# Four graph layers on eight cores: gated stages over whole graphs of 512 nodes in place of halves of 256, and another start

## The chip, the cores and the metric

One Trainium2 chip, all 8 cores, the same program on each. A core holds 2 of the 16 graphs; nothing is exchanged between cores. The metric is the device time of the slowest core in microseconds (us). Each core has a matmul engine (TensorE, PE in the profile; its weight loads are PEld), VectorE (DVE), ScalarE (ACT), GpSimd (POOL), a queue engine (SyncE, SP) and 16 DMA engines.

## What is computed

Each graph has 512 nodes with 128 features (`x[g]` is 512 x 128, D = 128), and all share the adjacency `adj` (512 x 512). Four layers follow each other, each with a residual and a row norm. The first is a gated network of five steps, where almost all of the change lies:

```python
def step(h, _):
    m_in = jnp.einsum('nm,bmd->bnd', in_matrix, h)      # in_matrix = out_matrix = adj
    m_out = jnp.einsum('nm,bmd->bnd', out_matrix, h)
    av = jnp.concatenate([m_in, m_out], axis=-1)
    u3 = h @ u3_w.T + u3_b
    z = jax.nn.sigmoid(av @ w3_w.T + w3_b + u3)
    r = jax.nn.sigmoid(av @ w4_w.T + w4_b + u3)
    hv = jnp.tanh(av @ w5_w.T + w5_b + (r * h @ u5_w.T + u5_b))
    h = (1.0 - z) * h + z * hv
    return (h, None)
...
x = _layernorm(x + _L0_gnn_ref(...5 steps...), axis=-1)   # gated steps
x = _layernorm(x + _L1_gnn_ref(x, adj, W, a_src, a_dst), axis=-1)   # attention over masked edges, elu
x = _layernorm(x + _L2_gnn_ref(x, adj, adj, weight_1), axis=-1)     # adj^k x, k = 0..3, times weights
x = _layernorm(x + _L3_gnn_ref(x, a, adj, adj), axis=-1)            # edge scores, column softmax, sigmoid
```

## The kernel before, in words

Each engine has a list of stages, written out by hand, and runs it strictly in that order; a stage waits on semaphores for its inputs and raises one at its end. Arguments of a gated stage are (graph g, step, half a) and, for messages, the part of the sum over nodes. So the tables of numbers set the order of all work.

A gated step of one graph, per half of 256 nodes:

- **messages** (`message_high`, `message_low`; matmul lines L298, L300, L256): adjacency times state. Both are split into a high and a low part of type fp32r, and three products are added: state high by adjacency high, state high by adjacency low, state low by adjacency high. That is 4 node tiles x 3 = 12 matmuls with a moving operand of 128x256.
- `taken_high` (ACT, L570) and `taken_low` (DVE, L768) copy the messages out of the PSUM bank as `mT_hi` and `mT_lo`.
- **gates** (`high_mm` L252 and L253, `low_mm` L256): `state_part` (weights u3), `r_high` and `r_low` (w4), `candidate_part` (w5) and `z_sum` (w34, added to the same sum after r was read), 3 matmuls each. `candidate_state` (L364) is one plain fp32 matmul, which shows as two instructions.
- `r_tanh` L620, `z_tanh` L625, `candidate_tanh` L630 on ACT; `reset` L892, `keep_old` L898, `update_fresh` L904, `update` L911 on DVE give the new state `hT`.
- `to_natural` (L373) turns `hT` back with 4 transposes per graph; `natural_high` (ACT) and `natural_low` (DVE) split it into `hN_hi` and `hN_lo` for the next messages, `state_high` and `state_low` split `hT`.

In `bank<-adjT_hi,hN_hi` the trace names the bank that is written and the two operands. The two graphs alternate on every engine; graph 1 lags by about one step. The end of graph 0's gated layer (`x1_turn` L380, `near_row` L387, `project` L397, then scores, probabilities and `attend` L413) runs between graph 1's steps 3 and 4. `x2_turn` (L422) opens the third layer (`weigh` L437, `lift` L448), and the last layer ends with `gather` (L477). `keep_warm` (L268) are matmuls whose result nobody reads.

**The start.** SP issues, in this order: x of graph 0, four adjacency pieces (`adjT`, 256 KB each: half a, two node tiles each), the gate weights, x of graph 1, the rest. PE turns x of graph 0 (L318), multiplies two plain fp32 tiles of the first piece (L287), does 7 unused products (`warm_up`, L262), and then waits for the split adjacency. `weight_sums` (L817), `w4_parts`, `w5_parts` and `w34_parts` on DVE prepare the gate weights after the first `taken_low`.

Of the kernel before, what the change touches and what calls it, by code (L numbers as in the profile page):

```python
# [30 lines left out]

def build(nc, x_nat, adj_nat, adj_tr, keep_pack, late_pack, temp_pack, w_gat, out):
    _, G, NT, D = x_nat.shape
# [6 lines left out]
    with ExitStack() as ctx:  # L40
# [110 lines left out]
        def turned_nodes(g, a):
            return turned_in(g, a).rearrange("p (t d) -> p t d", t=HT)
# [71 lines left out]
        def _(sp):  # L224
            sp.dma_start(x_all[:, 0:1], x_nat[:, 0:1]).then_inc(x_loaded[0], 16)
            sp.dma_start(adjT[:, 0, 0:HT, :], adj_tr[:, 0, 0:HT, :]).then_inc(adjT_loaded[0], 16)
            sp.dma_start(adjT[:, 0, HT:NT, :], adj_tr[:, 0, HT:NT, :]).then_inc(adjT_loaded[1], 16)
            sp.dma_start(adjT[:, 1, 0:HT, :], adj_tr[:, 1, 0:HT, :]).then_inc(adjT_loaded[2], 16)
            sp.dma_start(adjT[:, 1, HT:NT, :], adj_tr[:, 1, HT:NT, :]).then_inc(adjT_loaded[3], 16)
            gates_end, end = TEMP["w3T"][1], TEMP["cheb"][1]  # L230
            sp.dma_start(temp[:, 0:gates_end], temp_pack[:, 0:gates_end]).then_inc(gates_loaded, 16)
            sp.dma_start(x_all[:, 1:2], x_nat[:, 1:2]).then_inc(x_loaded[1], 16)
# [13 lines left out]
        def _(pe):  # L246
# [23 lines left out]
            def fold():  # L270
# [993 lines left out]
```

## Time and profile before

| | |
|---|---|
| runs, us | 157.79, 175.81, 157.47; median 157.79 |
| the profiled execution | 157.05 us |
| its span (slowest core, core 6) | 155.3 us; the cores lie between 152.1 and 155.3 |
| outside the span | 1.75 us |
| mean granted TensorE clock | 0.990 to 0.995 |
| instructions | 3159 |

Times in the rows are microseconds from the start of core 6's span, if no other core is named. A row of the time line gives start, duration, engine, line and operation; in brackets stands the idle time of the engine before it and who ended it. A matmul's duration contains the way through the array, so that neighbours overlap: what one costs on the engine is the distance of the starts. In the chain of waits each piece is listed with what it adds.

### The profile page before, as it was taken

The page shows a single profiled execution, that of the slowest core. Times are in us where ns is not written, and L with a number is a line of the kernel's source. Part 1 is how long each engine was busy: PE and PEld are TensorE (multiplying, and loading weights), DVE is VectorE, ACT ScalarE, POOL GpSimd, SP SyncE. Part 2 cuts the span into 40 slices and gives each one's busy share as a digit, 9 for nine tenths or more (in the row PEclk, how much of TensorE's full clock was granted, in tenths as well). Part 3 has the DMA queues.
Part 4 walks back from the last instruction along what each step waited for, and adds up shares of the span by engine and source line. Part 5 has one row for each costly group of instructions (what it writes and reads, how often), then busy time and mean ns, then how long its engine had stood idle before and what let it go on. Part 6 is the DMA issues. An engine that isn't in the chain of part 4 may idle for free.

```text
span 155.3 us, 3159 instructions; the slowest of 8 cores (152.1 to 155.3 us)
## 1 busy us (share of the span) xinstructions
PE 138.4 (89%) x1102; PEld 132.7 (85%) x1102; DVE 117.5 (76%) x452; ACT 90.1 (58%) x219; POOL 13.1 (8%) x23
## 2 busy tenths in 40 slices
PE   0289999999999999999999997899999999979930
PEld 0179999999999999999879894799999999979920
DVE  0256899898788938999999999882944386649993
ACT  3172687455877455782879944697321296448610
POOL 0000000000000000001100014000122200310052
PEclk9999999999999999999999999999999999999997
DMA  3899200000000000000000000000000000000002
GB/s 74 154 330 308 114 4 2 2 0 4 0 0 4 0 0 0 0 6 0 0 0 4 0 0 2 4 0 2 0 4 0 0 0 4 2 0 4 0 34 101
DMA packets 2319, 4.53 MB, mean 29 GB/s; under 512 B 256, under 2 KB 1152, under 8 KB 2176
## 3 DMA queue, kind: packets, MB, share of 16 engines
q1 hardware_dynamic: 2160, 4.13, 9.0%
q10 hardware_dynamic: 144, 0.20, 0.6%
q8 instruction: 9, 0.15, 0.4%
q14 instruction: 6, 0.05, 0.1%
HBM read 3.81 MB, written 0.52 MB: 28 GB/s over the span
## 4 chain that ended last, share of the span: by engine, by line
PE 71%; DVE 15%; DMA 5%; ACT 2%; issue 2%; POOL 1%; POOLq 1%; SPq 0%; DVEq 0%; ACTq 0%
PE bank L448 14%; PE bank L256 12%; PE bank L298 6%; PE bank L300 6%; PE bank L252 6%; PE bank L253 6%; PE bank L437 5%; PE bank L364 5%; DMA adjT<-adj_tr 5%; DVE stats L938 3%; PE bank L373 2%; PE bank L413 2%; PE bank L262 2%; DVE scores L1059 2%; DVE x_all L960 1%
## 5 line engine op out<-in xcount | busy, mean ns | idle before, releaser
L448 PE MATMUL bank<-lifted,adjT 128*128 128x130 f32 x192 | 23.4, 275 | 0.0
L1196 POOL TENSOR_TENSOR rstd<-var_eps,minus_half 128x2 f32<-128x2 f32 x16 | 11.7, 734 | 134.4 <-DVE var_eps L954 118.5
L448 PEld LDWEIGHTS bank<-lifted,adjT 128*128 128x128 f32 x192 | 22.4, 191 | 0.0
L298 PE MATMUL bank<-adjT_hi,hN_hi 128*128 128x256 f32 x78 | 21.9, 306 | 0.3 <-ACT hN_hi L570 0.3
L300 PE MATMUL bank<-adjT_lo,hN_hi 128*128 128x256 f32 x78 | 20.1, 283 | 0.0
L252 PE MATMUL bank<-mT_hi,w_hi 128*128 128x256 f32 x60 | 19.2, 321 | 0.0
L253 PE MATMUL bank<-mT_hi,w_lo 128*128 128x256 f32 x60 | 16.9, 282 | 0.0
L256 PE MATMUL bank<-mT_lo,w_hi 128*128 128x256 f32 x60 | 16.9, 284 | 0.0
L298 PEld LDWEIGHTS bank<-adjT_hi,hN_hi 128*128 128x128 f32 x78 | 15.0, 192 | 0.7 <-ACT hN_hi L570 0.5
L300 PEld LDWEIGHTS bank<-adjT_lo,hN_hi 128*128 128x128 f32 x78 | 14.9, 191 | 0.2
L256 PE MATMUL bank<-adjT_hi,hN_lo 128*128 128x256 f32 x78 | 14.8, 286 | 0.0
L570 ACT ACTIVATE mT_hi<-bank 128x256 fp32r<-128x256 f32 x20 | 7.5, 380 | 11.2 <-PE bank L256 11.1
L620 ACT ACTIVATE work<-bank,bias_r 128x256 f32<-128x256 f32 x20 | 9.2, 472 | 5.6 <-PE bank L256 5.5
L364 PE MATMUL bank<-work,u5h 128*128 128x256 f32 x40 | 12.0, 382 | 0.0
L252 PEld LDWEIGHTS bank<-mT_hi,w_hi 128*128 128x128 f32 x60 | 11.4, 191 | 0.4 <-DVE w_lo L768 0.2
L256 PEld LDWEIGHTS bank<-adjT_hi,hN_lo 128*128 128x128 f32 x78 | 11.7, 191 | 0.1
L253 PEld LDWEIGHTS bank<-mT_hi,w_lo 128*128 128x128 f32 x60 | 11.4, 191 | 0.2
L256 PEld LDWEIGHTS bank<-mT_lo,w_hi 128*128 128x128 f32 x60 | 11.3, 190 | 0.0
L630 ACT ACTIVATE work<-bank,bias_h 128x256 f32<-128x256 f32 x20 | 9.4, 477 | 2.8 <-PE bank L364 2.8
L625 ACT ACTIVATE work<-bank,bias_z 128x256 f32<-128x256 f32 x20 | 9.4, 473 | 1.7 <-PE bank L256 1.5
L892 DVE SCALAR_TENSOR_TENSOR work<-work,hT 128x256 f32<-128x256 f32 x20 | 8.2, 422 | 2.7 <-ACT work L620 2.5
L904 DVE SCALAR_TENSOR_TENSOR work<-work 128x256 f32<-128x256 f32 x20 | 8.4, 422 | 1.9 <-ACT work L625 0.9
(147 smaller groups left out, 331.7 us busy)
## 6 DMA issues: line engine op xcount, KB each, us to landing
adjT<-adj_tr SPq DMA_DIRECT2D x4, 256.0 KB, 8.2
mask<-adj_nat SPq DMA_DIRECT2D x1, 1024.0 KB, 10.8
x_all<-x_nat SPq DMA_DIRECT2D x2, 256.0 KB, 6.7
out<-x_all SPq DMA_DIRECT2D x4, 128.0 KB, 1.9
temp<-temp_pack SPq DMA_DIRECT2D x1, 448.0 KB, 9.1
temp<-temp_pack SPq DMA_DIRECT2D x1, 384.0 KB, 8.9
keep<-keep_pack ACTq DMA_DIRECT2D x1, 194.5 KB, 5.6
late<-late_pack SPq DMA_DIRECT2D x1, 66.0 KB, 8.1
```

The source lines that it names most:

```text
L252: mm(psum, w_hi, mv_hi, start=start, stop=False, skip_group_check=True)
L253: return mm(psum, w_lo, mv_hi, start=False, stop=False, skip_group_check=True)
L256: return mm(psum, w_hi, mv_lo, start=False, stop=stop, skip_group_check=True)
L298: mm(messages_in(g, a), hN_hi[g][:, j, :], adjT_hi[:, a, j, :], start=(j == 0), stop=False, skip_group_check=True)
L300: mm(messages_in(g, a), hN_hi[g][:, j, :], adjT_lo[:, a, j, :], start=False, stop=False, skip_group_check=True)
L364: mm(candidate_in(g, a), u5h[:, :], rh[g][:, half(a)], start=False, stop=True, skip_group_check=True).then_inc(candidate_ready[g], 1)
L448: last = mm(cheb_rows(g, power, b)[:, t, :], adjT[:, b, j, tile(t)], lifted[g][:, nth, j, :], start=False, stop=(j == NT - 1), skip_group_ ...
L620: nc.scalar.activation(tr[g][:, half(a)], gates_in(g, a), ACT.Tanh, bias=bias_r[:, :], scale=0.5 / 2**step).then_inc(tr_ready[g], 1)
L625: nc.scalar.activation(tz[g][:, half(a)], gates_in(g, a), ACT.Tanh, bias=bias_z[:, :], scale=0.5 / 2**step).then_inc(tz_ready[g], 1)
L630: nc.scalar.activation(th[g][:, half(a)], candidate_in(g, a), ACT.Tanh, bias=bias_h[:, :], scale=1 / 2**step).then_inc(th_ready[g], 1)
L904: stt(fresh[g][:, half(a)], tz[g][:, half(a)], 1.0, th[g][:, half(a)], ALU.add, ALU.mult).then_inc(fresh_ready[g], 1)
L1196: tt(rstd[i][g][:, tiles], var_eps[i][g][:, tiles], minus_half[:, tiles], ALU.pow).then_inc(rstd_ready[g], 1)
```

## The change

1. **Width.** All gated stages lose the argument for the half; each takes one PSUM bank of 512 columns. A matmul of 128x256 twice becomes one of 128x512, and so do the copies, tanhs and updates on ACT and DVE. A message stage keeps its part (two node tiles), the low products come in one stage of four. `to_natural` stays at 4 transposes.
2. **First message.** Graph 0's first message is four plain fp32 matmuls of 128x512 (`message_tile`), one for each adjacency tile as it lands; `hN_hi` and `hN_lo` of graph 0 are not made for step 0. Graph 1's first message still uses the split parts.
3. **Start.** 9 unused products stand ahead of everything on PE and 8 behind the first transposes; ACT's function load comes first. `x_nat` and `adj_tr` lie so in memory that each load is one contiguous block: the adjacency pieces are now node tiles of 512 columns, 256 KB as before, issued in the same place.
4. **Order.** All three tables are new. On DVE the gate weights stand ahead of `taken_low` of graph 0. In the last layer `pair_means`, `pair_sums` and `pair_row` of graph 1 stand ahead of graph 0's `gather`, 14 of the unused products come after the last `gather` (before they stood ahead of graph 1's first), and ACT's `sigmoid` of graph 0 stands ahead of graph 1's first `edge_exp`.

```diff
-            sp.dma_start(x_all[:, 0:1], x_nat[:, 0:1]).then_inc(x_loaded[0], 16)
-            sp.dma_start(adjT[:, 0, 0:HT, :], adj_tr[:, 0, 0:HT, :]).then_inc(adjT_loaded[0], 16)
...
+            sp.dma_start(x_all[:, 0], x_nat[0]).then_inc(x_loaded[0], 16)
+            for j in range(NT):
+                sp.dma_start(adjT[:, j], adj_tr[j]).then_inc(adjT_loaded[j], 16)
...
+            def message_tile(j):
+
+                if j == 0:
+                    pe.wait_ge(x_loaded[0], 16)
+                pe.wait_ge(adjT_loaded[j], 16)
+                last = mm(messages_in(0), x_all[:, 0, j, :], adjT[:, j, :], start=(j == 0), stop=(j == NT - 1),
+                          skip_group_check=True)
+                if j == NT - 1:
+                    last.then_inc(m_ready[0], 1)
+
+            def message_high(g, step, part):
+                pe.wait_ge(hN_hi_ready[g], after(step) - (1 - g))
                 for j in range(part * HT, (part + 1) * HT):
-                    mm(messages_in(g, a), hN_hi[g][:, j, :], adjT_hi[:, a, j, :], start=(j == 0), stop=False,
+                    if not step:
+                        pe.wait_ge(adj_lo_ready, j + 1)
+                    mm(messages_in(g), hN_hi[g][:, j, :], adjT_hi[:, j, :], start=(j == 0), stop=False,
                        skip_group_check=True)
...
-            def candidate_part(g, step, a):
-                if not step and not a:
+            def candidate_part(g, step):
+                if not step:
                     pe.wait_ge(weight_steps, 6)
-                pe.wait_ge(m_hi_ready[g], at(step, a))
-
-                pe.wait_ge(m_lo_ready[g], at(step, a))
-                high_mm(candidate_in(g, a), w5_hi[:, :], w5_lo[:, :], mT_hi[g][:, half(a)], True)
-                low_mm(candidate_in(g, a), w5_hi[:, :], mT_lo[g][:, half(a)], False)
...
+                pe.wait_ge(m_hi_ready[g], after(step))
+                high_mm(candidate_in(g), w5_hi[:, :], w5_lo[:, :], mT_hi[g][:, :], True)
+                pe.wait_ge(m_lo_ready[g], after(step))
+                low_mm(candidate_in(g), w5_hi[:, :], mT_lo[g][:, :], False)
...
-                nc.scalar.activation(tr[g][:, half(a)], gates_in(g, a), ACT.Tanh, bias=bias_r[:, :],
+                nc.scalar.activation(tr[g], gates_in(g), ACT.Tanh, bias=bias_r[:, :],
                                      scale=0.5 / 2**step).then_inc(tr_ready[g], 1)
...
-                    (pair_sums, 1), (pair_row, 1), (gather, 0, 2), (gather, 0, 3), (keep_warm, 1, 0, 10),
-                    (keep_warm, 1, 1, 14), (gather, 1, 0), (gather, 1, 1), (gather, 1, 2), (gather, 1, 3)):
...
+                    (pair_means, 1), (pair_sums, 1), (pair_row, 1), (gather, 0, 0), (gather, 0, 2), (gather, 0, 1),
+                    (gather, 0, 3), (keep_warm, 1, 0, 10), (gather, 1, 0), (gather, 1, 1), (gather, 1, 2),
+                    (gather, 1, 3), (keep_warm, 1, 1, 14)):
```

In the rows of the order below, the last number of a buffer's name is the graph.

The start on PE. Before:

```order
L318 MATMUL bank4<-keep,x_all 128x128 x2
L318 MATMUL bank5<-keep,x_all 128x128 x2
L287 MATMUL bank0<-adjT,x_all 128x256 x2
L262 MATMUL bank7<-mean_of 128x128 x7
L298 MATMUL bank0<-adjT_hi,hN_hi_0 128x256
```

The start on PE in the changed kernel, up to graph 1's first message (bank2):

```order
L265 MATMUL bank3<-mean_of 128x128 x9
L314 MATMUL bank5<-keep,x_all 128x128 x4
L265 MATMUL bank3<-mean_of 128x128 x8
L288 MATMUL bank0<-adjT,x_all 128x512 x2
L255 MATMUL bank4<-hT_hi_0,u3_hi 128x512
L256 MATMUL bank4<-hT_hi_0,u3_lo 128x512
L259 MATMUL bank4<-hT_lo_0,u3_hi 128x512
L288 MATMUL bank0<-adjT,x_all 128x512 x2
L314 MATMUL bank7<-keep,x_all 128x128 x4
L255 MATMUL bank4<-mT_hi_0,w4_hi 128x512
L256 MATMUL bank4<-mT_hi_0,w4_lo 128x512
L298 MATMUL bank2<-adjT_hi,hN_hi_1 128x512
```

Unused products now come first, the fp32 messages follow the loads, and graph 1's turn and first message stand behind graph 0's `r_high` (mT_hi with w4) and ahead of its `r_low`.

The end of graph 0's third step (step number 2) on ACT; L630 (now L583) is `candidate_tanh`, `hN_hi_1` is `natural_high` of graph 1, `hT_hi` is `state_high`. Before:

```order
L570 ACTIVATE hT_hi_1<-hT_1 128x256
L570 ACTIVATE hN_hi_1<-bank6 128x256
L570 ACTIVATE hN_hi_1<-bank7 128x256
L625 ACTIVATE work_0<-bank4,bias_z 128x256
L630 ACTIVATE work_0<-bank0,bias_h 128x256
L625 ACTIVATE work_0<-bank5,bias_z 128x256
L630 ACTIVATE work_0<-bank1,bias_h 128x256
```

The same place in the changed kernel:

```order
L583 ACTIVATE work_1<-bank3,bias_h 128x512 [waits candidate_ready_1]
L578 ACTIVATE work_0<-bank4,bias_z 128x512 [waits z_ready_0]
L583 ACTIVATE work_0<-bank1,bias_h 128x512 [waits candidate_ready_0]
L524 ACTIVATE hN_hi_1<-bank7 128x512 [waits h_turned_1]
L524 ACTIVATE hT_hi_1<-hT_1 128x512 [waits h_ready_1]
L524 ACTIVATE hT_hi_0<-hT_0 128x512 [waits h_ready_0]
```

Graph 1's `natural_high` stood ahead of graph 0's two last tanhs, and now stands behind them.

The same place on PE; L364 (now L358) is `candidate_state`, L373 (now L367) `to_natural`, bank2 and bank3 take graph 1's message. Before:

```order
L256 MATMUL bank1<-mT_lo_0,w5_hi 128x256
L364 MATMUL bank1<-work_0,u5h 128x256
L298 MATMUL bank3<-adjT_hi,hN_hi_1 128x256
L300 MATMUL bank3<-adjT_lo,hN_hi_1 128x256
L298 MATMUL bank3<-adjT_hi,hN_hi_1 128x256
```

In the changed kernel:

```order
L259 MATMUL bank4<-mT_lo_0,w34_hi 128x512
L358 MATMUL bank1<-work_0,u5h 128x512
L367 MATMUL bank7<-keep,hT_1 128x128 x4
L298 MATMUL bank2<-adjT_hi,hN_hi_1 128x512
L300 MATMUL bank2<-adjT_lo,hN_hi_1 128x512
```

Graph 1's `to_natural` has moved behind graph 0's `candidate_state`, so that between the two and graph 1's next message nothing but its 4 transposes is left.

## Rows read from the trace of the kernel before

**Rows 1.** The page's first part: busy time and share of each engine.

```profile
PE 138.4 (89%) x1102; PEld 132.7 (85%) x1102; DVE 117.5 (76%) x452; ACT 90.1 (58%) x219; POOL 13.1 (8%) x23
```

**Rows 2.** Busy time by stretch: PE, PEld, DVE, ACT, POOL; granted clock; DMA.

```profile
13.10:76.00 62.90, 62.90 (x504) 61.85 (x503) 53.37 (x167) 39.81 (x107) 1.45 (x2) 1.00 0.06 18
76.00:98.00 22.00, 20.00 (x142) 16.63 (x141) 21.20 (x92) 16.07 (x38) 2.75 (x4) 1.00 0.00 1
98.00:134.00 36.00, 35.97 (x320) 35.78 (x321) 22.67 (x104) 20.08 (x45) 4.08 (x6) 1.00 0.01 2
134.00:155.30 21.30, 13.73 (x120) 13.26 (x118) 15.60 (x76) 8.66 (x20) 4.56 (x7) 0.95 0.07 26
```

**Rows 3.** Time line of the start, all engines.

```profile
11.14 1.23 ACT L570 ACTIVATE adjT_hi<-adjT 128x512 fp32r<-128x512 f32 x2 [0.93 <-DMA adjT<-adj_tr]
12.75 0.68 DVE L768 TENSOR_TENSOR adjT_lo<-adjT,adjT_hi 128x512 fp32r<-128x512 f32 x1
14.87 0.55 DVE L817 TENSOR_TENSOR w_sum<-temp 128x384 f32<-128x384 f32 x1
16.18 0.29 DVE L768 TENSOR_TENSOR w_lo<-w_sum,w_hi 128x128 fp32r<-128x128 f32 x1
16.77 0.47 ACT L620 ACTIVATE work<-bank,bias_r 128x256 f32<-128x256 f32 x1 [0.48 <-PE bank L256]
17.28 0.43 DVE L892 SCALAR_TENSOR_TENSOR work<-work,hT 128x256 f32<-128x256 f32 x1 [0.48 <-ACT work L620]
```

**Rows 4.** Time line of PE, step 0 of graph 1 and the first message of step 1.

```profile
22.61 0.28 PE L298 MATMUL bank<-adjT_hi,hN_hi 128*128 128x256 f32 x1
22.73 0.28 PE L300 MATMUL bank<-adjT_lo,hN_hi 128*128 128x256 f32 x1
26.29 0.47 PE L298 MATMUL bank<-adjT_hi,hN_hi 128*128 128x256 f32 x1
```

**Rows 5.** The same on core 0, right after its unused products.

```profile
12.67 0.41 PE L298 MATMUL bank<-adjT_hi,hN_hi 128*128 128x256 f32 x1
12.88 0.40 PE L300 MATMUL bank<-adjT_lo,hN_hi 128*128 128x256 f32 x1
```

**Rows 6.** The chain of waits: start, us, piece.

```profile
26.20 0.43 PE bank L364 x2
30.65 0.44 PE bank L373 x4
98.01 0.44 PE bank L422 x2
106.31 0.89 PE bank L413 x8
130.38 3.59 PE bank L448 x32
```

**Rows 7.** Groups by form: busy us, mean ns of one, idle before.

```profile
L620 ACT ACTIVATE work<-bank,bias_r 128x256 f32<-128x256 f32 x20 | 9.2, 472 | 5.6 <-PE bank L256 5.5
L570 ACT ACTIVATE work<-bank 128x512 f32<-128x512 f32 x8 | 4.5, 592 | 1.7 <-PE bank L407 1.7
L570 ACT ACTIVATE work<-bank 128x256 f32<-128x256 f32 x4 | 1.4, 378 | 0.4 <-PE bank L380 0.3
L892 DVE SCALAR_TENSOR_TENSOR work<-work,hT 128x256 f32<-128x256 f32 x20 | 8.2, 422 | 2.7 <-ACT work L620 2.5
L768 DVE TENSOR_TENSOR adjT_lo<-adjT,adjT_hi 128x512 fp32r<-128x512 f32 x4 | 2.7, 687 | 1.4 <-ACT adjT_hi L570 1.4
```

**Rows 8.** Time line: a tanh behind `candidate_state`; `near_row`; graph 1's last message.

```profile
26.68 0.47 ACT L630 ACTIVATE work<-bank,bias_h 128x256 f32<-128x256 f32 x1 [0.19 <-PE bank L364]
...
77.29 1.10 PE L387 MATMUL bank<-work,w_dst 128*128 128x512 f32 x2 [0.19 <-ACT work L570]
...
79.97 0.39 PE L298 MATMUL bank<-adjT_hi,hN_hi 128*128 128x256 f32 x1 [0.26 <-ACT hN_hi L570]
```

**Rows 9.** Time line of ACT in the last layer: graph 1's first `edge_exp`.

```profile
141.64 0.72 ACT L703 ACTIVATE scores<-scores,col_shift 128x512 f32<-128x512 f32 x1
```

More of the change, by code:

```diff
@@ L351, in z_sum @@
-            def z_sum(g, step, a):
-                if not step and not a:
-                    pe.wait_ge(weight_steps, 8)
-                pe.wait_ge(tr_ready[g], at(step, a))
-                high_mm(gates_in(g, a), w34_hi[:, :], w34_lo[:, :], mT_hi[g][:, half(a)], False)
-                low_mm(gates_in(g, a), w34_hi[:, :], mT_lo[g][:, half(a)], True).then_inc(z_ready[g], 1)
-            def candidate_state(g, step, a):
-                if not step and not a:
+                pe.wait_ge(h_hi_ready[g], after(step))
@@ new lines, in _ @@
+                    (message_high, 1, 3, 1), (message_low, 1, 3), (to_natural, 0, 4), (state_part, 1, 3),
+                    (r_high, 1, 3), (r_low, 1, 3), (candidate_part, 1, 3), (z_sum, 1, 3), (candidate_state, 1, 3),
+                    (x1_turn, 0, 0), (x1_turn, 0, 1), (near_row, 0), (to_natural, 1, 3), (project, 0, 0),
+                    (project, 0, 1), (message_high, 1, 4, 0), (message_high, 1, 4, 1), (message_low, 1, 4),
+                    (state_part, 1, 4), (r_high, 1, 4), (r_low, 1, 4), (candidate_part, 1, 4), (prob_turn, 0, 0),
@@ new lines, in reset, with keep_old, update_fresh @@
+            def reset(g, step):
+                dve.wait_ge(tr_ready[g], after(step))
+                stt(rh[g], tr[g], 1.0, hT[g][:, :], ALU.add, ALU.mult).then_inc(rh_ready[g], 1)
+            def keep_old(g, step):
+                dve.wait_ge(tz_ready[g], after(step))
+                stt(kept[g], tz[g], 1.0, hT[g][:, :], ALU.subtract, ALU.mult).then_inc(kept_ready[g], 1)
+            def update_fresh(g, step):
+                dve.wait_ge(th_ready[g], after(step))
+                dve.wait_ge(tz_ready[g], after(step))
+                stt(fresh[g], tz[g], 1.0, th[g], ALU.add, ALU.mult).then_inc(fresh_ready[g], 1)
@@ L919, in x1_residual, with update, natural_low @@
+            def update(g, step):
+                dve.wait_ge(fresh_ready[g], after(step))
+                dve.wait_ge(kept_ready[g], after(step))
+                stt(hT[g][:, :], fresh[g], 2.0**step, kept[g], ALU.mult, ALU.subtract).then_inc(h_ready[g], 1)
+            def natural_low(g, step):
+                dve.wait_ge(hN_hi_ready[g], after(step) - (1 - g))
+                rest(hN_lo[g][:, :, :], turned_nodes(g), hN_hi[g][:, :, :]).then_inc(hN_lo_ready[g], 1)
             def x1_residual(g, a):
-                dve.wait_ge(h_turned[g], at(LAST, a))
```

602 lines of the change are left out of this document (242 added, 360 removed).

## The prediction, made before the changed kernel ran

> **What bounds the kernel now.** I read the busy shares first: PE is busy for 89% of the span, DVE 76%, ACT 58% [rows 1]. The windows tell where that average comes from [rows 2]. From 13.1 to 76 PE is busy for 62.9 of 62.9 us, and from 98 to 134 for 35.97 of 36: there only PE's own work counts. From 76 to 98 PE has 2.0 us idle while DVE is busy for 21.2 of 22: graph 0's attention and graph 1's last steps share DVE there. From 134 on a chain through all engines ends the kernel. At the start the adjacency is awaited: ACT waits 0.93 us for the third piece and splits the last two only from 11.14 on [rows 3]. The gated layer fills the stretch up to 76 and part of the next; the change touches that, the start, and the order elsewhere.
>
> **Prices.** A split matmul of 128x256 costs PE 0.12 us, the distance of the starts (22.61 to 22.73 [rows 4]; starts are rounded, I take 0.1195). On core 0 the same matmul costs 0.21 (12.67 to 12.88) just before that engine speeds up [rows 5]: 256 columns at 1.2 GHz are 213 ns, so the slow level leaves nothing over; at 2.4 GHz they are 107 ns and 13 remain. `candidate_state` costs 0.43 per half and `to_natural` 0.44 per graph [rows 6]. On ACT a PSUM tile of 512 takes 0.59 for a copy; a tanh of 256 takes 0.47, and one of 512 I put at 0.69 (an estimate: 0.592 less 0.378 for a copy of 256, added; twice the half, 0.94, is the upper bound) [rows 7]. On DVE 256 columns take 0.42 and 512 take 0.69 [rows 7]. Handing over costs 0.04 from ACT to DVE (16.77 + 0.47, then 17.28) [rows 3] and 0.2 from PE to ACT: a matmul lasts 0.28 and frees PE after 0.12 [rows 4], so 0.16 for the way out, and the tanh starts 0.05 behind the end of its `candidate_state` (26.20 + 0.43, then 26.68) [rows 6, 8].
>
> **Term 1, width on PE: minus 3.5 us.** What does a 512-column split matmul cost? If the 13 ns are a cost per instruction or per weight load, which the slow level hides, it is 213 plus some 5, as plain fp32 (two passes of 256 columns for 128x256 take 0.43, thus 0.215 each; 128-column ones 0.89/8 = 0.111) [rows 6]: 0.218. If they come from the rate at which a column is fetched, the price doubles to 0.239. I take 0.218, since 128x130 and 128x128 in fp32 cost the same (3.59/32 = 0.112 and 0.111) [rows 6], as a fixed bound per weight load would have it. Each pair saves 0.021. From step 1 on up to graph 1's step 4 there are 7 graph-steps of 24 such matmuls: 168 x 0.021 = 3.5; at 0.239 it is 0.
>
> The Trainium skill bears on this: "TensorE: Matmul & The Clock Gate", LDWEIGHTS, puts a weight load at columns/1.2, so 107 ns for 128 columns at any level, about a 256-column matmul's own time; its isolated gap for 512 columns gives 216 ns. By that term 1 would be 168 x 0.023 = 3.9; the equal 0.111 and 0.112 agree with it.
>
> **Term 2, the start: minus 2.7 us.** The loads are as large as before and issued in the same place, so I give their new layout nothing. ACT split the last two pieces back to back (11.14 to 12.37), so the last had landed by 11.75 [rows 3]. With PE fast by then (17 unused products and 4 transposes ahead of it) the last fp32 tile, 4 x 0.215 = 0.86, ends at 12.6 and `taken_high` at 13.4. Next DVE binds: the last `adj_low` ends near 13.1 (13.43 before, with half a `start_low` in between), then w_sum, w4 and w5 as before (14.87 to 16.47 = 1.6) [rows 3], w34's difference 0.3 and `taken_low` 0.6: 15.6. `r_low` and its tanh end at 16.75. Before, the two halves' tanhs ended at 17.24 and 18.15. On PE from 14.2: `r_high` 0.44, graph 1's high messages 1.75 with `r_low` waiting until 15.65 in between, low 0.87 (17.6), z 0.65, candidate 0.65, state 0.86 (19.8), the fold 0.6, graph 1's state, r and candidate parts 1.95 (22.4), `to_natural` 0.44, z and candidate state 1.5 (24.4). Before, message 1 started at 26.29 [rows 4], with 0.36 + 0.43 of step 0 still behind it: 27.1. If the fast level comes late, PE's four tiles cost 1.7 each and `r_low` comes 0.8 later. Bounds: minus 1.5 and minus 4, the latter if the weights' chain on DVE overlaps with less waiting.
>
> **Term 3, new gaps on PE: plus 3.5 us.** One graph-step is now, in a row: messages 12 x 0.218 = 2.6, hand-over 0.2, high and low copy 0.6 + 0.7, `r_low` 0.2 + 0.2, tanh and reset 0.7 + 0.7, candidate state 0.9 + 0.2, tanh, fresh and update 0.7 + 0.7 + 0.7, turn and copy 0.4 + 0.2 + 0.6: 11.3 us, while both graphs' PE work per step is 2 x (24 x 0.218 + 0.86 + 0.44) = 13.1. So it can be covered, but each queue is strict, and halves no longer cover each other. I walked the PE table from 24.4 on. Places where PE waits: after graph 0's `candidate_state` of step 2 only 0.44 of transposes stand ahead of graph 1's message, whose `natural_high` is queued behind graph 0's last tanh on ACT (0.2 + 0.7 + 0.6 + 0.05 later): 1.0 us; `z_sum` behind a single candidate part (0.2 + 0.7 + 0.05 against 0.65) twice 0.3, and the `candidate_state` behind it 0.1; `z_sum` of graph 1 step 2 behind graph 0's last tanh 0.4; resets behind an update or behind graph 0's row norms 0.25 + 0.5; `taken_low` behind `x1_residual` 0.2; small ones 0.2; `near_row` behind the norms 0.6. That is 3.9, and before some 0.4 stood in the same stretch (0.19 and 0.26 at 77.29 and 79.97 [rows 8]). Bounds: 0.5, if hand-overs overlap and the fillers suffice, and 7.
>
> The skill's same page, Architectural detail, calls ACT's and DVE's queues strict FIFO, which speaks against the change: with wider instructions whatever stands behind a late one waits longer. The rows have no such case this size; without it term 3 would be near its lower bound and the time about 152.5.
>
> With these three, graph 1's last message starts at 79.97 - 2.7 - 3.5 + 3.5 = 77.3.
>
> **Term 4, the stretch to 98: plus 1.3 us.** `near_row`, which lets DVE start graph 0's scores, came at 77.29 [rows 8] and comes at 75.1. Its end, `x2_turn`, was at 98.01 [rows 6]. DVE's work there shrinks little: seven pairs of 0.42 become 0.69 [rows 7], 1.0 us by durations, of which I count half, since neighbours overlap already. But graph 1's step 4 comes whole: reset, keep, fresh, update and the whole `to_natural` stand ahead of graph 0's `scaled_rows`. Walking the DVE table from 76.2 on, `scaled_rows` of graph 0 comes at 89.9, and `x2_turn` at 96.6. A lead of 2.7 is thus 1.4. Bounds 0 and 2.7.
>
> **Term 5, from there to the end: 0.** The lifts are the same matmuls, PE bound; 36 us stay. In the last layer graph 0's gather (4 x 0.9) runs behind `pair_row` in the place of unused products, and is over by 141.5. ACT's sigmoid of graph 0 (two of 256 columns, 0.38 each) now stands ahead of the first `edge_exp` at 141.64 [rows 7, 9], which may cost up to 0.7, but DVE's column steps come later anyway. The 14 unused products at the end lie beside DVE's norms. Bounds minus 0.3 and plus 0.7.
>
> **Sum.** 157.05 - 2.7 - 3.5 + 3.5 + 1.3 = **155.65**, against the profiled execution of 157.05; the median of the runs, 157.79, is 0.7 above that. About 2% is what a measurement of this kernel can tell from no change.
>
> **Rivals.** *The order covers the gaps* (22%): term 3 falls to 0.5 and term 4 to about 0.7: 152.0. For it: 89% PE with no gap in 63 us shows how well such tables can fit; against it the one place with 0.44 of cover, which cannot be filled.
> *Columns set the price* (15%): 0.239 for 512. Terms 1 and 2 lose 213 x 0.021 = 4.5, of which the gaps absorb about 1.2, since PE arrives later at them: 158.9. For it: the slow level shows no overhead at all; against it the equal fp32 prices.
> *The chain of a whole graph becomes the bound* (10%): slower. A step lasts as long as the chain, 11.3 plus its waiting in queues, once that waiting passes 1.8 us. The forecast's step is 13.1 + 0.9 = 14.0, thus 2.7 of waiting; at 3.05 the kernel is as slow as before, and at 3.8 the step is 15.1, four of which add 4.4: 160.0. For it: DVE carries 53.4 us of work in 62.9 [rows 2], and the mask and `cheb` stages stand in its queue too; against it, DVE and ACT both get cheaper.
> *The start does nothing*, since the weight chain on DVE and the arrival of the gate weights set it: inside the forecast's range, at 157 to 158 (3%).
>
> **Chances and range.** Forecast 50% (its own range 153.8 to 157.4), rivals 22, 15, 10 and 3. The range 151.6 to 159.2 leaves out half of the slower case, and the tips of the two others. Faster by over 2% (below 153.9): the first rival and the lower edge of the forecast, 0.30. Slower by over 2% (above 160.2): half of the third, and tips, 0.09. Within: 0.61.
>
> **What would show it.** Starts of 512-column split matmuls 0.218 apart (term 1) or 0.239. Message 1 of graph 0 at 24.4 (term 2). PE idle of some 4 us between there and graph 1's last message at 77.3, with the longest gap, 1.0, ahead of graph 1's message of step 2, ended by ACT's `hN_hi` (term 3). `x2_turn` at 96.6 (term 4), 36 us to the end of the lifts, 21 behind that (term 5). I am wrong if adjacency tiles land much earlier or later, or if the unused products leave PE at the slow level while the tiles arrive.

## Result and the profile after

The changed kernel takes **160.32 us** (median of 4 runs, 159.24 to 160.65) against 157.91 for the kernel before: a ratio of 1.017, 95% interval 1.0135 to 1.0208. It is slower, where 155.65 was forecast with 151.6 to 159.2 as the range. The 157.91 is the median of the three times in the table ahead and a fourth, 158.02. Some executions are slower than the rest of their kernel, with a lower clock on some of their cores (175.81 of the kernel before; 172.82 and 209.09, 158.92, 158.57, and 157.99, 158.28 and 159.04 of four kernels below): ratios and intervals leave them out, medians hold them. The profiled execution took 160.65, its slowest core (2) spans 158.6.

The page's first part, and its row of the granted clock over 40 slices:

```profile
PE 144.3 (91%) x860; PEld 119.3 (75%) x860; DVE 112.4 (71%) x383; ACT 81.0 (51%) x158; POOL 12.7 (8%) x23
PEclk9999999999999999999999999999999999968998
```

Against [rows 1], DVE and ACT got cheaper by 5.1 and 9.1 us, as wider instructions should, but PE is busy for 5.9 us longer with fewer instructions, and the clock dips in slices 36 and 37 (from 138.8 us on). The spans of some cores:

```profile
core 0: 157.5 us, clock 0.977
core 1: 154.5 us, clock 1.000
core 2: 158.6 us, clock 0.985
...
core 5: 154.5 us, clock 1.000
```

The two cores with clock 1.000 (1 and 5) end at 154.5, near the 154.3 which was the median core before; the other six are 1.4 to 4.1 us later. So the average tells little: one has to see which stretch of which core grew. The stretches of core 2 by window, which answer to [rows 2]:

```profile
26.20:79.20 53.00, 51.24 (x216) 36.40 (x215) 41.03 (x92) 26.78 (x45) 1.39 (x2) 1.00 0.00 1
79.20:100.00 20.80, 18.00 (x107) 13.92 (x108) 19.41 (x79) 13.69 (x26) 2.76 (x4) 1.00 0.01 1
...
136.50:158.60 22.10, 15.69 (x120) 15.22 (x120) 15.71 (x76) 8.72 (x20) 4.22 (x6) 0.89 0.07 24
```

Starts of the same stages on PE's time line, in both kernels:

| from - to | before, core 6 | after, core 2 | all cores, before / after |
|---|---|---|---|
| start - message 1 of graph 0 | 26.29 | 26.16 | 23.0-26.3 / 22.6-26.2 (medians 25.3 / 23.2) |
| - `near_row` | 51.00 | 53.07 | 51.0 / 53.0-53.1 |
| - first `x2_turn` of graph 0 | 19.80 | 20.73 | 19.8 / 20.7-20.8 |
| - end of the last lift | 36.87 | 36.52 | same |
| - graph 1's `pair_means` | 2.11 | 2.10 | same |
| - graph 1's first gather | 8.91 | 9.52 | 8.91 / 8.67 (two cores), 9.5, 10.8-10.9 |
| - end | 10.28 | 10.54 | 10.2-10.4 / 10.4-10.9 |

The middle stretches are equal within 0.1 us on all eight cores; only the start and the last layer vary from core to core. The kernel lost on three counts: the gated layer (2.1 us, where 0.8 us of step 0 no longer lie in it), the attention stretch (0.9, less the 0.35 that follows), and the last layer (0.6 to 2.0 on six cores, -0.2 on the two with clock 1.000). The 0.35 us by which the lifts look shorter is a wait: before, the two halves of `x2_turn` stood 0.49 us of idle apart, now they follow each other. The start gained 2.0 on the median core and 0.1 between the slowest ones.

**The price of width.** Two neighbours on core 2, where [rows 4] shows 0.12:

```profile
17.05 0.40 PE L298 MATMUL bank<-adjT_hi,hN_hi 128*128 128x512 f32 x1
17.28 0.40 PE L300 MATMUL bank<-adjT_lo,hN_hi 128*128 128x512 f32 x1
```

0.230 apart: neither 0.218 nor 0.239.

**The longest gap**, ahead of graph 1's message of step 2, and the wait of `near_row` (which answers to [rows 8]):

```profile
46.88 0.66 PE L367 MATMUL bank<-keep,hT 128*128 128x128 f32 x4
46.94 0.69 ACT L583 ACTIVATE work<-bank,bias_h 128x512 f32<-128x512 f32 x1 [0.17 <-PE bank L358]
47.57 0.60 ACT L524 ACTIVATE hN_hi<-bank 128x512 fp32r<-128x512 f32 x1
48.22 0.53 PE L298 MATMUL bank<-adjT_hi,hN_hi 128*128 128x512 f32 x1 [0.69 <-ACT hN_hi L524]
...
79.23 1.10 PE L380 MATMUL bank<-work,w_dst 128*128 128x512 f32 x2 [0.56 <-ACT work L524]
```

The place is as forecast, the reason only half: the turn ends at 47.54 and the copy starts at 47.57, so the tanh ahead of it in ACT's queue, which ends at the same time (46.94 + 0.69), cost it next to nothing. The turn in its place began at 46.88, when DVE had just finished graph 1's new state (46.13 + 0.69). Even with an empty queue the copy could hardly have begun sooner; it is the chain of a whole graph that is bare here.

**The start of core 2** on PE: 9 unused products (18 passes of L265), the turn, 8 more, the first two fp32 tiles, and the other two:

```profile
1.05 4.21 PE L265 MATMUL bank<-mean_of 128*128 128x128 f32 x18 [1.05 <-DVE mean_of L708]
7.08 1.08 PE L314 MATMUL bank<-keep,x_all 128*128 128x128 f32 x4 [1.81 <-DMA keep<-keep_pack]
7.96 3.18 PE L265 MATMUL bank<-mean_of 128*128 128x128 f32 x16
10.97 1.88 PE L288 MATMUL bank<-adjT,x_all 128*128 128x512 f32 x4
...
13.39 1.88 PE L288 MATMUL bank<-adjT,x_all 128*128 128x512 f32 x4
```

The second group on core 0:

```profile
6.21 2.27 PE L265 MATMUL bank<-mean_of 128*128 128x128 f32 x16
```

The first group runs at the slow level, 1.2 GHz, on both cores (18 passes in 4.21 us, 0.22 from start to start, twice the 0.111 of the fast level). On core 0 `keep` has landed at 5.2 (at 4.0 to 5.4 on six cores), PE goes on at once and reaches the fast level within its second group. On core 2 `keep` lands at 6.9 (6.5 on core 7), PE idles 1.81 us for it and stays slow: the turn takes 1.08 us, 0.60 on a fast PE, and the second group 3.18. That group stands ahead of tiles that ACT is already splitting at 9.17.

**The loads land earlier than before.** Issue to landing, core 6 before and core 2 after:

```profile
adjT<-adj_tr SPq DMA_DIRECT2D x4, 256.0 KB, 8.2
```
```profile
adjT<-adj_tr SPq DMA_DIRECT2D x4, 256.0 KB, 7.3
```

On the median core the last adjacency piece lands at 9.8 us (10.6 before) and the gate weights at 11.1 (12.0 before). It is so in every trace: 9.1 to 9.8 and 10.5 to 11.1 with the new layout of the loads, 10.6 to 10.9 and 11.7 to 12.1 with the old one. The forecast gave the layout nothing. No run changes it alone, so that it is the layout which does this is likely and not shown.

**The last layer**, PE of core 2, then of core 5, whose clock stayed:

```profile
138.59 0.39 PE L448 MATMUL bank<-pq_cols,mean_of 128*128 128x8 f32 x2 [2.10 <-DVE pq_cols L955]
139.64 0.38 PE L460 MATMUL bank<-pq_squares,mean_of 128*128 128x1 f32 x2 [0.67 <-DVE pq_dev L971]
...
140.45 5.27 PE L470 MATMUL bank<-raised,scores 128*128 128x128 f32 x32
```
```profile
136.80 3.95 PE L470 MATMUL bank<-raised,scores 128*128 128x128 f32 x32
```

Graph 0's gather takes 5.27 us against 3.95; on core 0, where the clock fell earlier, 6.15. What in it holds the end is ACT, core 2 and then core 5:

```profile
145.31 0.83 ACT L662 ACTIVATE raised<-bank 128x256 f32<-128x256 f32 x2 [1.10 <-PE bank L470]
146.03 0.71 ACT L656 ACTIVATE scores<-scores,col_shift 128x512 f32<-128x512 f32 x1
```
```profile
140.55 0.65 ACT L662 ACTIVATE raised<-bank 128x256 f32<-128x256 f32 x2
141.08 0.73 ACT L656 ACTIVATE scores<-scores,col_shift 128x512 f32<-128x512 f32 x1
```

`sigmoid` of graph 0 (L662) waits for the last product of that gather, and graph 1's first `edge_exp` (L656) is queued behind it: 7.44 us behind `pair_means` on core 2, 6.05 on core 5. The Trainium skill ("TensorE: Matmul & The Clock Gate", Architectural detail) calls ACT's queue strict FIFO; the trace agrees, with the 1.4 us that L656 comes later though it needs nothing of the gather (DVE had the last of its inputs ready 5.5 us behind `pair_means` on both cores).

On PE a cause is in sight too. The kernel before, core 6:

```profile
133.80 1.95 PE L477 MATMUL bank<-raised,scores 128*128 128x128 f32 x16
136.07 0.39 PE L455 MATMUL bank<-pq_cols,mean_of 128*128 128x8 f32 x2 [0.32 <-DVE pq_cols L1023]
```

It ran half of that gather (1.95 us) between the last lift and `pair_means` and idled 0.32 us there; now PE idles 2.10. The 0.67 ahead of `pair_sums` stands in both. Core 0 by window, that idle time and the 7 us behind it:

```profile
134.00:136.60 2.60, 0.39 (x2) 0.30 (x2) 1.22 (x8) 1.21 (x4) 0.69 (x1) 1.00 0.00 0
136.60:143.60 7.00, 6.57 (x32) 6.57 (x33) 5.24 (x23) 2.93 (x5) 0.55 (x1) 0.51 0.00 0
```

### The profile page after: what moved, and what is told of

It is laid out like the page before. It is cut to its first block, busy times and chain, and to the rows that moved or that the text cites. A ratio compares the mean times of both kernels' runs of the same rounds, so it can differ in the third digit from the quotient of the medians.

```text
span 158.6 us, 2461 instructions; the slowest of 8 cores (154.5 to 158.6 us)
## 1 busy us (share of the span) xinstructions
PE 144.3 (91%) x860; PEld 119.3 (75%) x860; DVE 112.4 (71%) x383; ACT 81.0 (51%) x158; POOL 12.7 (8%) x23
## 4 chain that ended last, share of the span: by engine, by line
PE 73%; DVE 12%; ACT 5%; DMA 4%; issue 2%; POOL 1%; POOLq 1%; DVEq 0%; ACTq 0%
PE bank L441 14%; PE bank L259 10%; PE bank L358 6%; PE bank L298 5%; PE bank L255 5%; PE bank L300 5%; PE bank L256 5%; PE bank L430 5%; DMA keep<-keep_pack 4%; PE bank L470 3%; DVE stats L870 3%; PE bank L367 3%; PE bank L406 2%; PE bank L288 2%; PE bank L265 2%
## 5 line engine op out<-in xcount | busy, mean ns | idle before, releaser
L441 PE MATMUL bank<-lifted,adjT 128*128 128x130 f32 x192 | 23.2, 275 | 0.0
L1107 POOL TENSOR_TENSOR rstd<-var_eps,minus_half 128x2 f32<-128x2 f32 x16 | 11.3, 705 | 138.1 <-DVE var_eps L886 122.4
L441 PEld LDWEIGHTS bank<-lifted,adjT 128*128 128x128 f32 x192 | 22.3, 191 | 0.0
L298 PE MATMUL bank<-adjT_hi,hN_hi 128*128 128x512 f32 x36 | 15.8, 439 | 0.7 <-ACT hN_hi L524 0.7
L300 PE MATMUL bank<-adjT_lo,hN_hi 128*128 128x512 f32 x36 | 14.2, 393 | 0.0
L255 PE MATMUL bank<-mT_hi,w_hi 128*128 128x512 f32 x30 | 13.3, 443 | 0.6 <-ACT mT_hi L524 0.3
L259 PE MATMUL bank<-mT_lo,w_hi 128*128 128x512 f32 x30 | 12.2, 408 | 0.0
L256 PE MATMUL bank<-mT_hi,w_lo 128*128 128x512 f32 x30 | 11.8, 392 | 0.0
L358 PE MATMUL bank<-work,u5h 128*128 128x512 f32 x20 | 10.5, 606 | 0.1
L259 PE MATMUL bank<-adjT_hi,hN_lo 128*128 128x512 f32 x36 | 9.5, 390 | 0.0
L470 PE MATMUL bank<-raised,scores 128*128 128x128 f32 x64 | 9.1, 311 | 0.2 <-DVE raised L1016 0.2
L470 PEld LDWEIGHTS bank<-raised,scores 128*128 128x128 f32 x64 | 9.0, 226 | 0.3 <-DVE raised L1016 0.3
L430 PE MATMUL bank<-w_cheb,x2T 128*128 128x130 f32 x64 | 8.8, 277 | 0.1
L265 PE MATMUL bank<-mean_of 128*128 128x128 f32 x34 | 7.4, 407 | 1.1 <-DVE mean_of L708 1.1
## 6 DMA issues: line engine op xcount, KB each, us to landing
keep<-keep_pack ACTq DMA_DIRECT2D x1, 194.5 KB, 6.2
```

The lines of the kernel that those rows point to most:

```text
L255: mm(psum, w_hi, mv_hi, start=start, stop=False, skip_group_check=True)
L256: return mm(psum, w_lo, mv_hi, start=False, stop=False, skip_group_check=True)
L259: return mm(psum, w_hi, mv_lo, start=False, stop=stop, skip_group_check=True)
L265: mm(candidate_in(1)[:, 0:P], mean_of[:, :], mean_of[:, :], start=True, stop=True)
L298: mm(messages_in(g), hN_hi[g][:, j, :], adjT_hi[:, j, :], start=(j == 0), stop=False, skip_group_check=True)
L300: mm(messages_in(g), hN_hi[g][:, j, :], adjT_lo[:, j, :], start=False, stop=False, skip_group_check=True)
```

## Experiments

First the last layer: is it the lost clock that costs, and is it the idle time that loses it?

**Old order of the tail.**

```diff
-(pair_means, 1), (pair_sums, 1), (pair_row, 1), (gather, 0, 0), (gather, 0, 2), (gather, 0, 1), (gather, 0, 3),
-(keep_warm, 1, 0, 10), (gather, 1, 0) ... (gather, 1, 3), (keep_warm, 1, 1, 14)
+(gather, 0, 0), (gather, 0, 1), (pair_means, 1), (pair_sums, 1), (pair_row, 1), (gather, 0, 2), (gather, 0, 3),
+(keep_warm, 1, 0, 10), (keep_warm, 1, 1, 14), (gather, 1, 0) ... (gather, 1, 3)
```

> The changed kernel with the last 15 stages of PE in the order of the kernel before: graph 0's first two gathers ahead of graph 1's pair_means, both groups of unused products ahead of graph 1's gathers. Theory A (lost clock): PE's 2.1 us of idle between the last lift and pair_means, and 0.7 more behind it, come right before the stretch in which six of eight cores run at granted clock 0.50; with the gap down to 0.3 + 0.7 every core keeps clock 1.00 until its last gather, graph 1's first gather starts 8.7 to 8.9 us behind pair_means on all cores (now 8.7 to 10.9), and the slowest core gets 1 to 2 us shorter: 158.3 to 159.3. Theory B (the slow stretch is idle time of other engines, since DVE's column steps set the end): the same 160.3 within 0.5.

162.05 us, ratio to before 1.024 (1.0175 to 1.0314): neither theory had this. Core 0, its clock intact:

```profile
138.51 2.05 PE L470 MATMUL bank<-raised,scores 128*128 128x128 f32 x16 [0.84 <-DVE raised L1016]
140.40 5.52 PE L271 MATMUL bank<-mean_of 128*128 128x128 f32 x48
```

Now the 24 unused products end last: DVE's order is still the new one, in which graph 0's third share comes behind `column_terms`, so the gather's second half waits 0.84 and everything behind it is late; graph 1's gather starts 10.02 us behind `pair_means` on six cores. With 0.32 + 0.67 + 0.84 us of idle two cores lost the clock as well (12.95 and 11.65 us to that gather). So this run decides nothing on the clock: PE's old order is no test without DVE's.

**Filling the gap** with 18, then 9 unused products (36 and 18 passes):

```diff
+def idle_fill(products):
+    for _ in range(products):
+        mm(prow_bank(1)[:, 0:P], mean_of[:, :], mean_of[:, :], start=True, stop=True)
-(pair_means, 1),
+(idle_fill, 18), (pair_means, 1),      # second run: 9
```

> The changed kernel with 18 unused products of 128x128 (about 2.0 us) directly ahead of graph 1's pair_means, nothing moved. Theory A (the idle time itself costs the clock, whatever work fills it): as in the run with the old order, clock 1.00 up to the last gather on all cores, 158.3 to 159.3. If it is the place of the gathers that matters and not the idle time: 160.3 or above, with graph 1's first gather still 9.5 to 10.9 us behind pair_means on most cores.

160.66 us, ratio 1.018 (1.0125 to 1.0232). The clock stayed at 0.997 to 1.000 on all cores and the first gather comes 8.57 us behind `pair_means`, but I had mispriced a product (two passes, 0.214): the fill lasts 3.85 us and `pair_means` comes 1.75 late. The time alone would speak for the rival; the clock and the 8.57 us speak against it. The gain of the clock and the loss cancel.

> The changed kernel with 9 unused products ahead of graph 1's pair_means, half as many as in the run with 18, where they lasted 3.85 us (0.214 each, two passes) and so put pair_means off by 1.75 us while the clock stayed at 1.00. Theory A (idle time there costs the clock, and the clock costs time): 1.93 us fit into the 2.1 us of idle, pair_means stays 2.1 us behind the last lift, graph 1's first gather 8.6 us behind it on every core, and the kernel ends 1 to 1.8 us earlier than the changed one: 158.5 to 159.3. Rival: the same 160.3, if the cores that set the end are set by their start alone; or the clock falls all the same in the 0.67 us ahead of pair_sums.

**159.07 us**, ratio 1.010 (1.0067 to 1.0138). Core 5, the slowest:

```profile
135.70 2.17 PE L275 MATMUL bank<-mean_of 128*128 128x128 f32 x18
137.97 0.39 PE L452 MATMUL bank<-pq_cols,mean_of 128*128 128x8 f32 x2
```

On every core `pair_means` stays 2.10 behind the last lift, the gather follows 8.67 later, clock 0.995 to 1.000. Work without any use saves some 1.1 us by the ratios (1.017 to 1.010, with intervals that just touch), and the clock of every core shows why: Theory A holds.

**The same loss put into the kernel before:** its last 15 PE stages in the changed order.

> The kernel before with only the last 15 stages of PE in the order of the changed kernel. Theory A: the granted clock falls to 0.50 for some us behind pair_means on most cores, mean clock of those cores about 0.977 to 0.987, and the kernel gets 1 to 2 us slower than before: about 159. Theory B: 157.9 as before, within 0.5.

159.14 us, ratio 1.009 (1.0055 to 1.0125). In the profiled execution all eight cores lost the clock, three of them for longer (mean 0.978, against 0.987 to 0.989); on core 1:

```profile
136.87 0.39 PE L455 MATMUL bank<-pq_cols,mean_of 128*128 128x8 f32 x2 [2.10 <-DVE pq_cols L1024]
...
139.26 6.00 PE L477 MATMUL bank<-raised,scores 128*128 128x128 f32 x32
```

`pair_means` to graph 1's gather is 9.2 us on five cores and 10.4 to 10.6 on those three (8.91 before). In the other three executions some cores kept a mean clock of 1.000. The mechanism works from both sides.

Then the start.

**One group of 9.** `(warm_up, 8)` behind graph 0's turn is taken out.

> The changed kernel without the second group of 8 unused products (behind start_turn of graph 0). Theory C: these products are on the path of the start, since PE is busy with them from 6.2 to 8.3 us on core 0 and from 8.0 to 11.0 on core 2 while adjacency tiles have landed; without them message 1 of graph 0 starts 1.0 to 2.5 us earlier (23.5 on core 0, 26.2 on core 2) and the kernel ends 1 to 2 us earlier, 158.3 to 159.3. Rival D: without them PE stays at its slow level through the four fp32 tiles (1.7 us for each in place of 0.9), so message 1 starts no earlier, or up to 1 us later: 160 to 161.

159.91 us, ratio 1.0155 (1.0115 to 1.0195). Six cores start message 1 at 22.3 to 22.6 (Theory C); cores 0 and 3, whose `keep` landed at 6.0 to 6.3, at 24.0 (Rival D). Core 0:

```profile
6.36 1.09 PE L314 MATMUL bank<-keep,x_all 128*128 128x128 f32 x4 [1.09 <-DMA keep<-keep_pack]
7.24 3.56 PE L288 MATMUL bank<-adjT,x_all 128*128 128x512 f32 x4
```

Four fp32 passes in 3.56 us, where the next four take 1.88: the slow level. Both theories held for the start, on different cores, and the latter set the end (spans 157.8 and 157.6, the other cores at most 155.2), so the kernel gained less than Theory C said. About half of these two cores' lag is the start's; their clock also fell early in the last layer (10.8 us from `pair_means` to graph 1's gather, 8.7 to 9.5 on the others).

**One group of 14**, `(warm_up, 14), (start_turn, 0),`.

> The changed kernel with one group of 14 unused products at the start in place of 9 ahead of graph 0's turn and 8 behind it. In each run two or three cores get their keep load at 6.0 to 7.0 us and not at 4.0 to 5.7, and those cores set the end. Theory E (start): there PE idles for keep behind its 9 products, loses the fast level, and runs tiles or unused products at half speed; with PE busy until 6.3 us no core waits for more than 0.7 us, message 1 of graph 0 starts at 22.3 to 23.2 on all cores, and the kernel takes 158.0 to 159.3. Rival: the late cores stay late by what keep is late (2 us), message 1 there at 24 or more, as with one group of 9: 159.9.

**158.67 us**, ratio 1.009 (1.0049 to 1.0135). Message 1 at 22.3 to 23.4 on all cores, though `keep` landed at 4.0 to 6.3 again; on core 0, at 6.3, the turn takes 0.63 and the tiles 1.96:

```profile
6.46 0.63 PE L314 MATMUL bank<-keep,x_all 128*128 128x128 f32 x4 [0.30 <-DMA keep<-keep_pack]
8.24 1.96 PE L288 MATMUL bank<-adjT,x_all 128*128 128x512 f32 x4 [1.16 <-DMA adjT<-adj_tr]
```

**Both mends**: 14 products first and 9 in the gap.

> The changed kernel with both mends: 14 unused products first and no second group, and 9 ahead of graph 1's pair_means. Apart they gave 158.7 and 159.1 against 160.3. If start and lost clock are separate and add up: message 1 at 22.3 to 23.4 on all cores, clock 1.00 up to the last gather, 157.2 to 158.0, which is the kernel before within its noise; what is left of the change's cost is then the gated layer, 53.05 us in place of 51.0 with 0.8 more work in it. If the kernel stays at 158.5 or above, something else sets the end.

**157.10 us**, ratio 0.998 (0.9956 to 1.0006). They add up: 3.0 us by the ratios against 1.3 and 1.1 apart. All cores span 154.3 to 155.1. What keeps this kernel from being faster is the middle, 53.0 us from message 1 to `near_row` where halves take 51.0 with 0.8 more work in them. No run tells how much of that is the whole graphs' and how much the new order's.

**Width by itself.** Split matmuls of five widths and plain fp32 products behind the last gather:

```diff
-(keep_warm, 1, 1, 14)
+for columns in (64, 128, 256, 384, 512):
+    for _ in range(12):
+        mm(gates_in(0)[:, 0:columns], hN_hi[0][:, 0, :], adjT_hi[:, 0, 0:columns], start=True, stop=True)
+for columns in (256, 512):
+    for _ in range(6):
+        mm(gates_in(0)[:, 0:columns], mean_of[:, :], adjT[:, 0, 0:columns], start=True, stop=True)
```

> The changed kernel with its last group of unused products replaced by a measurement behind the last gather: 12 split matmuls each of 64, 128, 256, 384 and 512 columns with a weight load of 128 columns each, and 6 plain fp32 products of 256 and 512; the time of the kernel says nothing. The starts in the gated layer are 0.1195 apart at 256 columns and 0.230 at 512. If a fixed bound per weight load were all (the forecast's 0.218), 512 would read 0.218 here too and the 0.230 come from the kernel around it. If a part of the 13 ns is per instruction and a part per column: 384 columns near 0.175, 512 at 0.230, and 64 and 128 columns alike at 0.107 to 0.112 where the weight load binds.

Rows of core 0, one for each width (start, us for all of the row's matmuls together):

```profile
147.55 1.28 PE L276 MATMUL bank<-adjT_hi,hN_hi 128*128 128x64 f32 x10
148.92 1.17 PE L276 MATMUL bank<-adjT_hi,hN_hi 128*128 128x128 f32 x9
150.68 0.88 PE L276 MATMUL bank<-adjT_hi,hN_hi 128*128 128x256 f32 x6
152.17 1.55 PE L276 MATMUL bank<-adjT_hi,hN_hi 128*128 128x384 f32 x8
154.65 2.00 PE L276 MATMUL bank<-adjT_hi,hN_hi 128*128 128x512 f32 x8
157.13 1.24 PE L279 MATMUL bank<-adjT,mean_of 128*128 128x256 f32 x5
159.50 2.31 PE L279 MATMUL bank<-adjT,mean_of 128*128 128x512 f32 x5
```

A row ends with its last matmul, which lasts longer than the distance to the next: 0.277 at 64 and 128 columns, 0.283 at 256, 0.334 at 384, 0.39 at 512, and 0.379 and 0.592 in plain fp32. So the distances are (1.28 - 0.277)/9 = 0.111 at 64, 0.112 at 128, (0.88 - 0.283)/5 = 0.119 at 256, 0.174 at 384 and (2.00 - 0.39)/7 = 0.230 at 512. From 256 to 512 columns that adds 110.6 ns, not the 106.7 of 2.4 GHz: what is over is about 9 ns fixed and 3.7% per column. A pass of plain fp32 has hardly any of the latter: 0.215 and 0.4295, twice as much. That 64 and 128 columns cost the same does look like a bound that isn't one of columns; from 256 on it no longer sets the price of a split matmul. The forecast read such a bound from fp32 rows of 128 and 130 columns and carried it over to 512.

**Width undone**, everything else as changed: each 512-column split matmul issued as two of 256.

> The changed kernel with each split matmul of 512 columns issued as two of 256, all stages, waits and other engines as they are: only the width of term 1 is undone. From message 1 of graph 0 to near_row PE has 168 of them: if the width is worth 0.239 less 0.230, that stretch (53.05 us on every core) gets 1.3 to 1.6 us longer, less what its 4.4 us of gaps absorb: 53.8 to 54.6. By the forecast's 0.021 each it would get 3.5 longer, less the gaps' part: 55.5 or more.

Message 1 of graph 0 and `near_row`, first without and then with the halving, both on core 0:

```profile
23.50 0.79 PE L298 MATMUL bank<-adjT_hi,hN_hi 128*128 128x512 f32 x1
...
76.60 0.67 PE L380 MATMUL bank<-work,w_dst 128*128 128x512 f32 x1 [0.56 <-ACT work L524]
```
```profile
23.41 0.68 PE L255 MATMUL bank<-adjT_hi,hN_hi 128*128 128x256 f32 x1
...
77.65 0.67 PE L382 MATMUL bank<-work,w_dst 128*128 128x512 f32 x1 [0.56 <-ACT work L526]
```

54.24 us in place of 53.10, and 1.1 to 1.2 us more on the other cores too. Width is worth 1.1 us there, not 3.5 (one execution, read by its stretch and not by its time).

At last the kernel before, in halves, with the start alone.

**Unused products first** (14, ahead of graph 0's turn, none behind the first tiles).

> The kernel before with one thing of the changed one: the unused products stand first on PE (14, up to 6.3 us) instead of 7 behind the first fp32 tiles, where they take PE from 9.25 to 12.45 us on core 0 of before while the second piece of the adjacency has been split since 9.5. Everything else stays in halves. Theory F (the start's gain is that of the warm-up's place): message 1 of graph 0, at 23.0 to 26.3 before (median 25.3), starts 1.5 to 2.5 us earlier and the kernel takes 155.2 to 156.2. Rival (the gain needs the first message in fp32, since split tiles wait for ACT and DVE): at most 0.5 earlier, 156.7 to 157.2.

156.07 us, ratio 0.991 (0.9889 to 0.9935): the time that Theory F gave, though message 1 starts only at 24.3 to 25.8 in the profiled execution (the slowest of the six, 156.54), 0.5 us earlier on the slowest core and as the rival said. So the gain is real and Theory F's account of it isn't shown. The split tiles do wait for DVE, and the clock is lost in that wait on half of the cores, as on core 7 (PE's time line, then a window):

```profile
11.24 0.45 PE L298 MATMUL bank<-adjT_hi,hN_hi 128*128 128x256 f32 x1 [3.34 <-DVE adjT_lo L768]
```
```profile
12.00:14.00 2.00, 2.00 (x11) 2.00 (x11) 1.88 (x5) 0.38 (x1) 0.00 (x0) 0.50 1.10 369
```

**And the first message wholly in fp32**, still in halves:

```diff
-if (g, step, a, part) == (0, 0, 0, 0):
+if not step and not g:
     pe.wait_ge(x_loaded[g], 16)
-    pe.wait_ge(adjT_loaded[0], 16)
-    for j in range(HT):
+    pe.wait_ge(adjT_loaded[2 * a + part], 16)
+    for j in range(part * HT, (part + 1) * HT):
...
```

> The kernel before with both parts of the new start, still in halves: 14 unused products first, and graph 0's first message wholly in fp32 as the four pieces of the adjacency land (its low parts left out; graph 0's first node states are still split, which nothing reads now). If the start is what the change gains and the whole graphs are what it loses, message 1 of graph 0 starts at 21.6 to 22.6 on most cores, 51.0 us lie from there to near_row, the last layer keeps clock 1.00 with 8.9 us from pair_means to graph 1's first gather, and the kernel takes 154.3 to 155.7, faster than both. Rival: DVE's weight parts set the start in either form, then as the run with the warm-up alone.

**155.63 us, ratio 0.988** (0.9859 to 0.9900): faster than both kernels; in the profiled execution all cores lie within 152.6 to 153.5, clock 0.990 to 0.994. Message 1 starts at 23.7 to 24.6, later than the 21.6 to 22.6 that I expected; the loads here are those of before, the last piece landing at 10.6 and the gate weights at 11.8 on the median core, 1.1 us later than with the changed kernel's layout (9.5 and 10.7 in the run with both mends). The rest is that of before to 0.05 us (51.0, 19.8, 36.9, 2.1, 8.91). On core 3 PE now waits for w4's low part:

```profile
14.32 0.39 PE L252 MATMUL bank<-mT_hi,w_hi 128*128 128x256 f32 x1 [1.23 <-DVE w_lo L769]
```

**w4's parts earlier on DVE.**

> The faster hybrid (before in halves with 14 unused products first and graph 0's first message in fp32), and DVE takes w_sum and w4's parts ahead of the last low part of the adjacency and of taken_low, w5's parts ahead of the latter's second half. In the hybrid PE waits 1.1 to 1.3 us for w4's low part (13.5 to 13.8 us), which DVE starts only after w_sum at 12.3 to 12.6, behind that adjacency tile. If DVE's queue is what sets the start now, w_sum starts at 11.0 to 11.4, when its load lands, message 1 starts 0.7 to 1.1 us earlier (23.0 to 23.5) and the kernel takes 154.5 to 155.0. Rival: PE or graph 1's split message, which needs the moved tile, sets it: 155.6 as the hybrid.

156.72 us, ratio 0.994 (0.9908 to 0.9972), not better than 155.63. That wait shrank to 0.16 us on core 1, and message 1 still starts at 24.1 on the median core, as without. In the profiled run core 4 got its second piece only at 10.7 us and core 0 its gate weights at 13.7; PE waited 1.93 us for these on core 0, and its clock fell to 0.50 at 16.9. That blurs the time. That graph 1's part of the start takes up the slack is only argued.

## Why the prediction was wrong

The steps that failed are three terms of the sum: width (term 1), 2.0 us too large; the start (term 2), 1.8 us too large on the slowest core; and the last layer (term 5), put at nothing where 0.9 us were lost on the slowest core and up to 2.0 on others.

**Term 1, width: the first step that failed.** It put 512 columns at 0.218; they take 0.230. The term is 168 x 0.009 = 1.5 us, not 3.5; undoing it cost 1.1, probably since the gaps take up a part. The inference from 128x130 costing what 128x128 costs in plain fp32 went from one kind of matmul to another, and could not tell in any case: at the 0.84 ns per column of plain fp32 in the run of widths, two more columns are 2 ns, and the rows read 0.112 and 0.111. The Trainium skill ("TensorE: Matmul & The Clock Gate", Back-to-back issue gap) has 216 ns for 512 columns as the isolated gap; the trace disagrees by 14 for the split matmul. The rival with 0.239 was nearer in the price, by 3 ns; its 158.9 us was nearer too, but without the start and the last layer that is luck.

**Term 2, the start: right on the median core and in part by luck, wrong on the slowest.** 24.4 was forecast, 2.7 us gained; six cores start at 22.6 to 23.6, the median core 2.0 + 0.8 earlier than before, but cores 2 and 7 start at 26.2 and 25.5, where the gain of the slowest is 0.9. The term left the loads where they were, and they landed 0.8 us earlier. The forecast's own condition, unused products that leave PE slow while tiles arrive, came true where `keep` landed late. The time is that of the slowest of eight, and I priced one core.

**Term 3, gaps: right in size, and in the place of the longest.** Forecast 3.9 us. Of the 53.05 us some 48.5 are work (51.0 less 0.8 of step 0, 0.2 of gap and the 1.5 of term 1), so 4.5 are gaps. The longest is where it was put, 0.69 us and not 1.0, behind the chain rather than behind ACT's queue. The chain itself was added up wrongly: its pieces come to 10.3 us, not 11.3, so its slack against the 13.1 us of PE's work was 2.8.

**Term 4: right in direction.** `near_row` to `x2_turn` grew by 0.9 us (0.8 was forecast), 0.6 of it left at the last lift; the stretch began too late for the rest of the term to show. That graph 1's whole step 4 on DVE is what costs it is argued, no run tests it.

**Term 5, the last layer: the third.** The lifts stayed. The last layer did not: I looked at when DVE needs the gather's result, and at ACT's queue by 0.7 us, but not at what the moved gather had been doing for PE. It kept it busy ahead of `pair_means`. Six of eight cores lose the fast level there: 0.9 us with the clock falling late, 2.1 to 2.2 falling early, against the two cores that keep it; the forecast's bound was 0.7. No rival had this mechanism. The slower one named, the whole graph's chain as the bound, gave 160.0, but that is chance: it wanted steps of 15.1 us with 13.1 of work, so some 8 us of gaps, and there are 4.5.

From 155.65: +1.8 by the start of the slowest core, +2.4 in the gated layer (width 2.0, gaps 0.6, the rest -0.2), -0.3 from `near_row` to the last lift, +0.9 behind it and +0.2 around the span come to 160.65.

## What to carry to other kernels

Before moving real work away from a gap of PE, ask what the engine does in that gap afterwards: here 1.9 us of matmuls, or of products nobody reads, decided 1.1 us a few stages later, through the clock and a queue. Time the width of an instruction in the data type that it will have. And judge a start by the latest landing over the cores, with cover up to there: 14 products instead of 9 + 8 were worth 1.3 us by the ratios.

## What the runs showed of the hardware

A PE that had been busy at granted clock 1.00 for over 100 us fell to 0.50 (1.2 GHz) 2 to 5 us behind the last lift, mostly when it was busy again, on six of eight cores of the changed kernel's profiled execution: on three of them (0, 3 and 6) with no more than 2.10 to 2.3 us of idle before the fall, on the others with 2.10 + 0.67. With 0.32 + 0.67 us of idle it fell on none (the kernel before), with 0.67 alone on none, with 0.32 + 0.67 + 0.84 on two. The same program keeps or loses it from core to core, so a cost of this kind shows only over all cores.

The load of `keep` (194.5 KB) landed between 3.9 and 6.9 us, late on one to three cores that changed from run to run.
